# A GRU with an expert-choice layer: one transfer later, and an expert layer in wider units

## What was changed

SyncE waits until the last part of `W_hh` has landed before it issues the second x tile. In `expert`, the last call (all units that are left after the weights of the chosen tokens are known) takes four units at once where they share a slice of rows: each matmul then has 512 columns instead of 128, and there are a quarter as many. All other calls keep units of 128 columns. A few units may come singly first, up to the next slice of rows.

```diff
--- before.py
+++ after.py
@@ -236,6 +236,8 @@
             for kc in range(K):
                 sp.dma_start(whh[:, kc, :, :].rearrange("p g d -> p (g d)"),
                              w_hh[kc * P:(kc + 1) * P, :]).then_inc(whh_loaded[kc], 16)
+
+            sp.wait_ge(whh_loaded[K - 1], 16)
             load_x(1)
 
             sp.wait_ge(start_zeroed, 2)
@@ -455,19 +457,21 @@
 
             unit = 0
 
-            def expert(units):
+            def expert(units, widest=1):
 
                 nonlocal unit
-                for _ in range(min(units, NT * UNITS - unit)):
+                last = min(unit + units, NT * UNITS)
+                while unit < last:
                     n, kc, quarter = unit // UNITS, unit % UNITS // 4, unit % 4
-                    unit += 1
-                    cols = slice(quarter * P, (quarter + 1) * P)
+                    width = widest if quarter == 0 and unit + widest <= last else 1
+                    unit += width
+                    cols = slice(quarter * P, (quarter + width) * P)
                     if kc == 0 and quarter == 0:
                         pe.wait_ge(ffn_preset, n + 1)
                     for j in range(J):
                         mm = nc.tensor.matmul(bank(n)[Q * j:Q * (j + 1), cols], tile(n)[:, kc * P + Q * j:kc * P + Q * (j + 1)],
                                               we[:, kc, cols], start=False, stop=(kc == K - 1), skip_group_check=True)
-                    if kc == K - 1 and quarter == 3:
+                    if kc == K - 1 and quarter + width == 4:
                         mm.then_inc(ffn_done, 1)
 
             def router(quad):
@@ -570,7 +574,7 @@
                 mm = nc.tensor.matmul(weight_ps[:, g * NI:(g + 1) * NI], chosen[:, g * P:(g + 1) * P],
                                       group_of[:, :], start=True, stop=True, skip_group_check=True)
             mm.then_inc(weight_done, 1)
-            expert(NT * UNITS)
+            expert(NT * UNITS, widest=4)
 
         @block.vector
         def _(dve):
```

## The program it belongs to

```python
x = x + ffn(gru(cond, x, W_ih, W_hh, b_ih, b_hh), router_w, router_b, expert_w, expert_b)

# gru: B, T, D = 16, 256, 512; one step, h0 = cond
gi = x_t @ W_ih + b_ih                      # 3*D columns
gh = h @ W_hh + b_hh
r = sigmoid(i_r + h_r); z = sigmoid(i_z + h_z)
n = tanh(i_n + r * h_n)
h = (1 - z) * n + z * h                     # also the step's output

# ffn on the 4096 states, 16 experts of one shared weight, k = 256
S = softmax(xf @ router_w + router_b)
G, idx = top_k(S.T, k)                      # each expert chooses k tokens
out = xf[idx] @ expert_w + expert_b
y = zeros.at[idx].add(G[..., None] * out)
```

## The kernel as it stood

| | us |
|---|---|
| time, median of 3 runs (lowest to highest) | 1159.42 (1159.38 to 1160.44) |
| profiled execution, its own time | 1161.92 |
| profiled execution, span | 1159.3 |
| TensorE matmul busy | 1140.0 (98%) |
| VectorE busy | 770.7 (66%) |
| ScalarE busy | 362.9 (31%) |
| recurrent matmuls (L427), idle before them | 3.8, ended by the `W_hh` transfers |
| last matmul of the search (L570) to the last VectorE instruction | 1118.71 to 1156.03 |
| bytes moved from 1135 to 1140 us | 321 GB/s, DMA engines 99% busy |
| bytes moved, 1130 to 1135, 1140 to 1145, 1145 to 1150, 1150 to 1159 us | 273, 213, 280, 221 GB/s |

### One profiled run, no edit

How to read it: one execution, slowest core, us unless ns; L and a number is a source line. 1 busy time by engine, 2 the same in 40 slices (tenths; PEclk the granted TensorE clock), 3 DMA queues, 4 the chain that set the end, 5 groups by cost and what they waited for, 6 DMA issues and landing times.

```text
span 1159.3 us, 64715 instructions
## 1 busy us (share of the span) xinstructions
PE 1140.0 (98%) x29031; PEld 962.5 (83%) x29031; DVE 770.7 (66%) x4245; ACT 362.9 (31%) x1366; POOL 6.8 (1%) x31
## 2 busy tenths in 40 slices
PE   7999999999999999999999999999999999999996
PEld 4788888888888888888888888888888888888886
DVE  2777667676666666666666666666666666666975
ACT  1333333333233333333333233333323332333430
POOL 2000000000000000000000000000000000000000
PEclk9999999999999999999999999999999999999999
DMA  7311000111111100111110001111100000001018
GB/s 249 77 21 22 11 16 20 21 22 22 21 22 22 22 8 17 22 21 22 22 22 20 10 17 22 22 22 22 22 12 7 9 13 12 4 4 40 23 40 256
DMA packets 80266, 37.01 MB, mean 32 GB/s; under 512 B 69987, under 2 KB 69987, under 8 KB 79990
## 3 DMA queue, kind: packets, MB, share of 16 engines
q1 hardware_dynamic: 77648, 28.66, 10.3%
q10 hardware_dynamic: 2342, 4.24, 1.1%
HBM read 24.49 MB, written 8.39 MB: 28 GB/s over the span
## 4 chain that ended last, share of the span: by engine, by line
PE 95%; DVE 2%; DMA 1%; issue 1%; SPq 0%; ACT 0%; DVEq 0%
PE gates L427 57%; PE gates L412 29%; PE ffn_ps L468 5%; PE gates L468 3%; DMA whh<-in_L_cond_W_hh 1%; PE log_ps L477 1%; DVE wih L713 1%; SPq L234 0%; PE log_ps L550 0%; SPq L237 0%; DVE thr_upper L734 0%; DVE reached L729 0%; PE gates L570 0%; DVE wih L760 0%; DVE wih L791 0%
## 5 line engine op out<-in xcount | busy, mean ns | idle before, releaser
L427 PE MATMUL gates<-whh,tok 128*16 128x192 f32 x16384 | 713.2, 326 | 3.8 <-DMA whh<-in_L_cond_W_hh 3.8
L427 PEld LDWEIGHTS gates<-whh,tok 128*16 128x16 f32 x16384 | 566.7, 123 | 90.4 <-DMA whh<-in_L_cond_W_hh 4.6
L412 PE MATMUL gates<-wih,xT 128*32 128x192 f32 x8192 | 381.3, 327 | 0.0
L412 PEld LDWEIGHTS gates<-wih,xT 128*32 128x32 f32 x8192 | 264.1, 111 | 67.5 <-issue 0.4
L612 DVE SCALAR_TENSOR_TENSOR u<-th,gates 128x64 f32<-128x64 f32 x512 | 113.7, 222 | 304.2 <-ACT th L324 304.2
L324 ACT ACTIVATE th<-gates 128x128 f32<-128x128 f32 x512 | 139.7, 273 | 444.8 <-PE gates L427 444.8
L329 ACT ACTIVATE n_t<-v 128x64 f32<-128x64 f32 x512 | 131.4, 257 | 278.1 <-DVE v L616 278.1
L628 DVE STREAM_TRANSPOSE nT<-n_t 128x64 f32<-128x64 f32 x512 | 123.8, 242 | 0.0
L619 DVE STREAM_TRANSPOSE zT<-th 128x64 f32<-128x64 f32 x512 | 121.6, 238 | 0.0
L616 DVE SCALAR_TENSOR_TENSOR v<-u,gates 128x64 f32<-128x64 f32 x512 | 113.2, 221 | 8.7
L637 DVE SCALAR_TENSOR_TENSOR tok<-new_n,z_h 128x32 f32<-128x32 f32 x512 | 110.7, 216 | 8.7
(11 more groups left out here) (111 smaller groups left out, 147.5 us busy)
## 6 DMA issues: line engine op xcount, KB each, us to landing
x_in<-in_x SPq DMA_DIRECT2D x248, 32.0 KB, 2.1
xs<-in_x SPq DMA_DIRECT2D x26, 256.0 KB, 3.6
out<-tok SPq DMA_DIRECT2D x16, 256.0 KB, 3.5
out<-tok ACTq DMA_DIRECT2D x16, 256.0 KB, 3.6
wih<-in_L_cond_W_ih SPq DMA_DIRECT2D x4, 768.0 KB, 7.0
whh<-in_L_cond_W_hh SPq DMA_DIRECT2D x4, 768.0 KB, 13.0
whh<-in_x SPq DMA_DIRECT2D x6, 256.0 KB, 4.3
we<-in_L_ffn_expert_w SPq DMA_DIRECT2D x1, 1024.0 KB, 5.3
```

What stands on the lines that cost most here:

```text
L412: nc.tensor.matmul(gates[q % 2][a][Q * j:Q * (j + 1), IN:HN].rearrange("b (g k c) -> b g k c", g=G, k=KH), xT[:, n % 2, kc, first:first + ...
L427: mm = nc.tensor.matmul(gates[t // S % 2][a][Q * j:Q * j + rows, R_:GC].rearrange("b (g k c) -> b g k c", g=G, k=KH), columns, by_tile(whh ...
```

## Forecast, written ahead of the run

TensorE was taken to bound every later step, with the stores limiting the output stage's gain: 1159.4 - 3.0 (start) - 4.8 (output stage) = 1151.6 us, range 1149.0 to 1155.5 us.

## Timing with the edit

The kernel now needs 0.73% less time.

| | before | after |
|---|---|---|
| time, median (lowest to highest), 4 runs each, us | 1159.52 (1159.38 to 1160.44) | 1152.26 (1151.62 to 1153.96) |
| ratio of the times, 95% interval | | 0.9927 [0.9912, 0.9942] |
| span of the profiled execution, us | 1159.3 | 1150.7 |
| TensorE idle before the last recurrent weights' matmuls, us | 2.15 | 1.00 |
| start of L570 (after: L574), the end of the search, us | 1118.71 | 1117.12 |

The kernel is faster by 7.3 us at the median.

What follows compares the result with a forecast made beforehand.

Steps and rivals of the forecast that it cites:

- The gaps go: Output stage: TensorE's issue gaps, 4.86 us, are late instruction blocks; with 512 columns nearly all go, busy time stays.
- The stores limit it: Output stage: 7.3 MB of stores left at 1130 us, at 321 GB/s, end near 1154.5, not 1159.3 us: 4.8 us.
- The start: Kernel start: with the second x tile held back, the first step ends some 3.0 us earlier, shifting the end.
- The sum: Whole kernel: 1159.4 us less 3.0 us at the start and 4.8 us in the output stage gives 1151.6 us.
- The feared slower end: Output stage: wide matmuls overlapping only by twos end TensorE near 1173 us, kernel about 1174 us; chance of slower 0.04.

## Review

### Why the prediction was right

The forecast was 1151.6 us; the kernel took 1152.3 us, 7.3 us less than before. The main cause of the gain is that TensorE's instructions no longer come too late in the output stage (the stage after the search, where what is left of the expert layer's product runs while the results are stored). They are fetched in blocks of 128 matmuls with their 128 weight loads, over the same DMA engines that carry the stores. A block of 128-column matmuls is used up in 3.5 to 3.7 us, and under full stores TensorE could begin the next one only 0.3 to 1.7 us after that. In the trace of the kernel before, each of the five gaps ends 2.3 to 2.7 us after a packet of the instruction queue. With 512-column units alone the kernel took 1154.85 us instead of 1160.27 us on the same chip; with 256-column units, which need half as many instructions and not a quarter, it took 1155.07 us; with the old 128-column units and the stores held back until the last tile was done, the gaps vanished too and TensorE finished at 1148.7 us instead of 1155.3 us (0.7 us of this is a search that ended earlier). A price for each instruction, or a collision of matmuls and stores in memory, would have left one of these three otherwise.

The Trainium skill, "Runtime: NRT & Kernel Launch", section "Instruction fetch mechanics", says that instructions are brought in blocks of 16 KiB (256 instructions) by a DMA queue of their own. The traces agree: about 16 KB for each packet of the instruction queue, and gaps 128 matmul records apart. It calls the cost of crossing a block mostly hidden; here that held with idle DMA engines and not under the stores, where the five gaps stood at 4.86 us in one trace.

Point by point:

- **The gaps go.** The forecast named late blocks as their cause, said that busy time would stay, and counted 4.86 us. The mechanism was right and the size too low. Each gap also costs time at its edges: a block takes 3.70 us when gaps stand around it, and 3.50 us with the stores held back and no gap. From the last matmul of the search to VectorE's last instruction, the stores held back took 30.7 us and the kernel before 36.6 us, both with the stretch of low clock told below: 5.9 us for the gaps and their edges. Between two traces at full clock it was 34.8 us with 128 and 28.5 us with 512 columns: 6.3 us. Some tenths of this are not the gaps but the width itself, 3.43 us a tile instead of 3.50 us, which the forecast put at nothing.
- **The stores limit it.** The forecast let them run at 321 GB/s, the rate of the kernel before where it was fullest, and so held the end at 1154.5 us without the part at the start. The step that failed is this rate: once TensorE no longer paused, the stores came without a break and ran at 329 to 357 GB/s, and the spans with the wide units alone were 1151.9 to 1154.9 us. The end came to be set by when TensorE finished and a somewhat longer tail, not by the stores' rate all the way. The stores do take something back: from VectorE's last instruction to the end it was 4.0 us and became 4.8 to 5.1 us with 512 columns. So 6.3 us on TensorE's side became, in two measurements of the wide units alone, 5.4 and 5.6 us by the medians (5.0 and 5.9 us by the ratios), against 4.8 us forecast.
- **The start.** The second x tile's transfers were to wait for the last recurrent weights. The forecast had these weights 3.0 us earlier, and this step failed. They came 1.2 us earlier (21.08 against 22.28 us). The full rate began later than assumed (242 and 333 GB/s in the first two slices) and ended at 19.1 us instead of 18.1, and it took another 2.0 us until TensorE went on, instead of 1.2. What was not forecast is the clock: TensorE's idle time ahead of the last weights' matmuls was 1.0 us in the three traces of kernels that hold the tile back, and 1.9 to 2.2 us in the five that do not. The granted clock stayed at 1.00 in all of the three, and fell to 0.50, which is 1.2 GHz, for two to four microseconds in four of the five. Between the traces of the kernels before and after, the second step's recurrent matmuls began 2.0 us earlier. Of this 0.5 us went again near 39 us, where TensorE's chain was broken while the expert layer's weights and bias were on their way, as it was not before. A late block of instructions fits that: a packet of the instruction queue stands at 36.6 us and TensorE goes on at 39.1 us, 2.5 us later, as in the output stage; no run was made for it. What the clock gave did not reach the end of the search in the one trace that tells it alone: the kernel with 256-column units kept the full clock without the wait, was 1.0 us ahead of the kernel before at its second step, lost it in a gap that ended at 35.5 us, 2.7 us after such a packet, and its search ended at 1118.72 us against 1118.71 us. At the end of the search 1.4 us were left of the wait's gain: the last matmul of the search begins on average at 1117.1 us in the three traces with the wait, at 1118.5 us in the five without.
- **The sum.** The forecast's sum was 3.0 + 4.8 us. By the traces the start was worth about 1.4 us, and the output stage gave 5.4 to 5.6 us by the medians. The start was taken at double its worth, and the output stage a little under its own. The two errors offset each other in part, so it is partly luck that the total came within 0.7 us. On another chip the same pair of kernels was 7.0 us apart by the medians, 6.4 us by the ratio.
- **The stretch of low clock.** In the profile of before, TensorE's clock was at 0.50 from 1121 to 1124 us, and the first 248 records of the stage took 8.57 us instead of the 7.13 us of the kernel in which only the x tile waits, 1.4 us more. It came back with the stores held to the end and stayed away in the other six traces, though TensorE had sat idle for 1.3 us ahead of the search's last matmuls in every one. It comes and goes between executions, and is why the spans of the two first profiles differ by more than the times.
- **The feared slower end**, about 1174 us if wide matmuls overlapped only by twos, did not come: 512-column matmuls overlap over the four column groups as well as 128-column ones do, 3.43 us a tile against 3.50 us.

Left open: the time alone does not prove the wait's share. With the x tile's wait alone it was 1159.24 against 1160.27 us, ratio 0.9992 with an interval up to 1.0001. What carries it is where the search ends in eight traces.

### What to carry to other kernels

"Issue" gaps at equal counts of instructions, in a stretch where the DMA engines are full, were late instruction blocks here: compare the time one block of work lasts with the wait seen at its end. Make each instruction do more there; here the gaps were gone as soon as a block held 6.9 us of work instead of 3.5 us, and a further halving of the count gave 0.2 us by the medians, which is within the noise. At a start that waits for weights, count small-packet transfers that are not needed yet against the last weights, but take the end of the full rate and the completion from the trace, and do not expect all of the quiet time.

### What the runs showed of the hardware

- Blocks of TensorE's instructions came as packets of about 16 KB, one for each 127 matmul records with their weight loads (8 packets for 1016). With almost idle DMA engines 128-column units ran 3.5 us a tile without a gap; under stores at 213 to 321 GB/s they paused 0.3 to 1.7 us once for each block. With the stores held back a block's packet stood 0.3 to 0.9 us after TensorE began on the block before it, and under the stores 1.3 to 2.9 us after; TensorE went on 2.3 to 2.7 us after the packet.
- Something like it shows at the start: with the 256-column units, whose start is that of the kernel before, one execution's chain shows an issue gap of 0.70 us at 34.8 us, shortly after the expert weights' load; it ends 2.7 us after a packet of the instruction queue.
- An execution's own time exceeded its span by 2.4 to 3.1 us in the kernels with 128-column units and stores beside them, and by 2.1 us in those with wider units and in the one with the stores last. So about half a microsecond of the gain lies outside the span; nothing in the profiles says where.
